# A two-layer attention and expert kernel: the order of the attention end, the last row maxima and the last two units

**Trace summary.** How to read it: one execution, slowest core, us unless ns; L and a number is a source line. 1 busy time by engine, 2 the same in 40 slices (tenths; PEclk the granted TensorE clock), 3 DMA queues, 4 the chain that set the end, 5 groups by cost and what they waited for, 6 DMA issues and landing times.

```text
span 245.4 us, 4539 instructions
## 1 busy us (share of the span) xinstructions
PE 221.4 (90%) x1781; PEld 183.4 (75%) x1781; DVE 168.6 (69%) x350; ACT 137.7 (56%) x292; POOL 42.0 (17%) x33
## 2 busy tenths in 40 slices
PE   2998877899988986999999999999999997989995
PEld 2478744336864864789699878969988996979994
DVE  1586979866679789798918899893279895610122
ACT  2046800772392254487967668795888844584520
POOL 8520057700410000400003140000335000000000
PEclk9999999999999999899999999999999999999999
DMA  6941772170000000000000000000000000000000
GB/s 158 362 187 30 206 201 80 41 304 0 5 1 3 0 0 4 0 1 4 0 3 0 0 4 23 3 0 3 0 1 25 0 0 3 0 23 3 0 3 21
DMA packets 6959, 10.44 MB, mean 43 GB/s; under 512 B 850, under 2 KB 6170, under 8 KB 6682
## 3 DMA queue, kind: packets, MB, share of 16 engines
q1 hardware_dynamic: 6938, 10.15, 13.0%
HBM read 6.43 MB, written 0.52 MB: 28 GB/s over the span
## 4 chain that ended last, share of the span: by engine, by line
PE 55%; DVE 31%; issue 3%; ACT 3%; SPq 3%; DMA 2%; POOL 2%; DVEq 0%; ACTq 0%; POOLq 0%
PE PB L614 20%; DVE nmax L1073 10%; PE PB L508 4%; PE PB L594 4%; PE PB L498 4%; DVE weighted L1158 3%; PE PB L596 3%; PE PB L595 3%; PE PB L480 3%; DVE weighted L1145 3%; SPq L288 3%; DVE early L1119 2%; DVE early L220 2%; POOL early L220 2%; PE PB L413 1%
## 5 line engine op out<-in xcount | busy, mean ns | idle before, releaser
L915 ACT ACTIVATE hT<-PB,early_in 128x256 f32<-128x256 f32 x128 | 50.9, 474 | 29.4 <-PE PB L596 29.1
L614 PE MATMUL PB<-w,hT 128*128 128x128 f32 x512 | 65.1, 277 | 0.4 <-DVE xT L1225 0.4
L614 PEld LDWEIGHTS PB<-w,hT 128*128 128x128 f32 x512 | 60.9, 192 | 2.1 <-issue 0.4
L1073 DVE TENSOR_REDUCE nmax<-PB 128x1 f32<-128x512 f32 x64 | 40.3, 684 | 14.7 <-PE PB L480 14.3
L594 PE MATMUL PB<-x2h,w1h 128*128 128x256 f32 x128 | 40.9, 320 | 2.6 <-ACT hT L915 1.3
L847 ACT ACTIVATE pT<-PB 128x512 f32<-128x512 f32 x64 | 34.7, 594 | 14.9 <-PE PB L498 14.7
L595 PE MATMUL PB<-x2l,w1h 128*128 128x256 f32 x128 | 36.0, 281 | 0.0
L596 PE MATMUL PB<-x2h,w1l 128*128 128x256 f32 x128 | 35.9, 281 | 0.0
L1225 DVE SCALAR_TENSOR_TENSOR xT<-PB,comb,xT 128x128 f32<-128x128 f32 x48 | 14.6, 346 | 25.7 <-PE PB L614 25.3
L594 PEld LDWEIGHTS PB<-x2h,w1h 128*128 128x128 f32 x128 | 24.5, 191 | 6.3 <-ACT hT L915 4.1
L435 PE MATMUL PB<-ones 128*128 128x128 f32 x170 | 25.4, 278 | 0.9 <-DVE parts L1034 0.9
(11 more groups left out here) (146 smaller groups left out, 286.3 us busy)
## 6 DMA issues: line engine op xcount, KB each, us to landing
pT<-in_w SPq DMA_DIRECT2D x1, 2048.0 KB, 10.4
w<-in_w SPq DMA_DIRECT2D x1, 2048.0 KB
hT<-parts SPq DMA_DIRECT2D x12, 128.0 KB, 2.5
qst<-parts SPq DMA_DIRECT2D x6, 128.0 KB, 2.4
kst<-parts SPq DMA_DIRECT2D x6, 128.0 KB, 2.4
late_in<-in_late SPq DMA_DIRECT2D x1, 718.0 KB, 7.1
pT<-in_cut SPq DMA_DIRECT2D x3, 192.0 KB, 6.5
xT<-in_xT SPq DMA_DIRECT2D x2, 256.0 KB, 4.4
```

Source lines behind the costliest of these rows:

```text
L614: last = mm(PB[:, OUTB[e], t * P:(t + 1) * P], hT[:, k % RING, f, t * P:(t + 1) * P], w2[:, e, f, :], start=(f == 0), stop=(f == FT - 1))
L915: go(hT[:, k % RING, f, :], PB[:, HIDB + f // 2, (f % 2) * UT:(f % 2 + 1) * UT], ACT.Gelu_apprx_tanh, bias=early_in[:, EARLY["b1"]][:, e * ...
L1073: v_.tensor_reduce(nmax[:, u, i, h:h + 1], max_psum(u, h, i), AX.X, ALU.max, negate=True).then_inc(s["smax_red"], 1)
```

**Starting point.**

- time, median of 3 runs: 247.32 us (246.93 to 248.32)
- profiled execution: its own time, its span: 247.24 us, 245.4 us
- busy TensorE, VectorE, ScalarE, GpSimd: 221.4, 168.6, 137.7, 42.0 us
- chain that ended last, by engine: PE 55%, DVE 31%, issue 3%, ACT 3%
- granted TensorE clock over the span: 0.993
- key products (L220) on VectorE, on GpSimd, min/median/max: 1357/1358/3730 ns, 2569/2597/3676 ns

**Reference program.**

```python
# layer 0: modulated linear, layernorm, 8-head attention over 512 keys, residual
y  = clip(mod_linear(x, cond_512), -256, 256)
xn = layernorm(y)
q, k, v = (proj of the first 128 >> e channels of xn, e = quarter of the sequence)
a  = softmax(q @ k.T * 128 ** -0.5) @ v
x  = x + y + (a[..., :128 >> e] @ o_w[:m, :m].T + o_b)
# layer 1: per token, 16 "heads" of 8 channels attend to each other ("mixture")
kx = mod_linear(x, cond_512).reshape(2, 512, 16, 8)
mix = softmax(kx @ kx.T / sqrt(8)) @ kx
x2 = mod_linear(mix, cond_512)
# 8 experts, top 2 of the gate
comb = top2_normalised(softmax(x2 @ Wg + bg))
out = x + sum over e of (gelu(x2 @ W1[e] + b1[e]) @ W2[e] + b2[e]) * comb[..., e]
```

**Modification.** It rearranges the instruction lists of all five engines and gives some tiles other PSUM banks; no arithmetic is changed.

- Attention iterations: `mix_back`, `reciprocals`, `mix_out`, `attn_out` and `keys` come before the last three down-projections, with the scores of the next unit's first four heads among them; these are now in the banks of the attention's scores (`PROBB`).
- The key sums of unit v are made at the end of the iteration instead of the start of the next one; the gating of unit c (and in iteration 1 the mixture scores of unit v) follows there too. GpSimd's key products wait for VectorE's (`first_prod`), and `split_x2` comes behind them.
- Iterations 2 and 3: one up-projection ahead of each down-projection, four output banks in turn, the initial output at expert 2.

```diff
+def out_bank(u, e):
+
+    return OUTB[e] if adds_on_pool(u) else (OUTB[0], OUTB[1], PROBB + 1, SMALL)[e % RING]
+
 def max_psum(u, h, i):
     n = (u * H0 + h) * TU + i
-    return PB[:, (HIDB if u == U - 1 and h < GROUP else MAXB) + n % 2, :]
+    return PB[:, (PROBB if u == U - 1 and h < GROUP else MAXB) + n % 2, :]
...
-            pool.wait_ge(s["comb_ok"], c)
+        pool.wait_ge(s["first_prod"], c + 1)
         key_products(pool, TU - 1).then_inc(s["prod_ok"], 1)
...
     second_key_products(0)
-    for c in range(U):
-        u = c - 1
-        if u >= 0 and adds_on_pool(u):
-            add_scaled(u, RING)
-        if splits_on_pool(c):
-            split_x2(c)
-        if u >= 0 and adds_on_pool(u):
-            add_scaled(u, RING + 1)
-            add_scaled(u, RING + 2)
-        if c + 1 < U:
-            second_key_products(c + 1)
-        if u >= 0 and adds_on_pool(u):
-            add_scaled(u, RING + 3)
+    second_key_products(1)
+    for u in range(HALVES):
+        add_scaled(u, RING)
+        second_key_products(u + 2)
+        add_scaled(u, RING + 1)
+        split_x2(u + 1)
+        add_scaled(u, RING + 2)
+        add_scaled(u, RING + 3)
...
         if t == 0:
             pe.wait_ge(s["gelu_ok"], (k + 1) * FT)
-            if k >= 2:
-                free_output(k - 2)
+            if adds_on_pool(u) or (e < 2 and u < U - 1):
+                if k >= 2:
+                    free_output(k - 2)
+            elif u == U - 1 or e >= RING:
+                free_output(k - RING)
+            elif e == RING - 1:
+                pe.wait_ge(s["K2_ok"], U)
         for f in range(FT):
-            last = mm(PB[:, OUTB[e], t * P:(t + 1) * P], hT[:, k % RING, f, t * P:(t + 1) * P], w2[:, e, f, :],
+            last = mm(PB[:, out_bank(u, e), t * P:(t + 1) * P], hT[:, k % RING, f, t * P:(t + 1) * P], w2[:, e, f, :],
                       start=(f == 0), stop=(f == FT - 1))
         if t == TU - 1:
             last.then_inc(s["y2_ps"], 1)
...
             values(v, 1)
             up(u, RING + 1)
             denominators(v)
+            if v + 1 < U:
+                max_scores(v + 1, 0)
             down(u, RING, 0)
-            up(u, RING + 2)
-            down(u, RING, 1)
-            up(u, RING + 3)
             mix_back(c)
-            down(u, RING + 1, 0)
-            if v + 1 < U:
-                pe.wait_ge(s["gelu_ok"], (u + 1) * E * FT)
-                max_scores(v + 1, 0)
-            down(u, RING + 1, 1)
-            mix_out(c)
-            reciprocals(v)
             if v + 1 < U:
                 max_scores(v + 1, 1)
-            down(u, RING + 2, 0)
-            attn_out(v)
-            gate_scores(c)
+            reciprocals(v)
+            up(u, RING + 2)
+            mix_out(c)
             if v + 1 < U:
                 max_scores(v + 1, 2)
-            down(u, RING + 2, 1)
-            keys(v)
-            down(u, RING + 3, 0)
+            down(u, RING, 1)
+            attn_out(v)
             if v + 1 < U:
                 max_scores(v + 1, 3)
-            down(u, RING + 3, 1)
+            up(u, RING + 3, (0,))
+            gate_scores(c)
+            keys(v)
+            up(u, RING + 3, (1,))
+            for e in range(RING + 1, E):
+                if e == E - 1 and v + 1 < U:
+                    pe.wait_ge(s["smax_red"], ((v + 1) * H0 + GROUP) * TU)
+                down(u, e, 0)
+                down(u, e, 1)
...
         else:
+            up(u, 0)
+            up(u, 1)
             down(u, 0, 0)
             down(u, 0, 1)
-            up(u, RING)
-            down(u, 1, 0)
-            down(u, 1, 1)
-            pe.wait_ge(s["init_ok"], u + 1)
-            up(u, RING + 1)
-            for p in range(2 * TU):
-                down(u, 2 + p // TU, p % TU)
-                if p == TU - 1:
-                    up(u, RING + 2)
-            up(u, RING + 3)
-            if c is not None:
-                mix_back(c)
-            for e in range(RING, E):
+            for e in range(1, E):
+                if e + 1 < E - 1:
+                    up(u, e + 1)
+                if e == E - 2 and c is not None:
+                    mix_back(c)
+                if e == START[u]:
+                    start_output(u)
                 down(u, e, 0)
+                if e == START[u] - 1:
+                    if u < U - 1:
+                        free_output(u * E - 1)
+                    combine_rows(u)
+                if e + 1 == E - 2:
+                    up(u, E - 1)
+                if e == E - 2 and c is not None:
+                    mix_out(c)
                 down(u, e, 1)
-                if c is not None:
-                    if e == RING:
-                        mix_out(c)
-                    if e == RING + 1:
-                        gate_scores(c)
+                if e == E - 2 and c is not None:
+                    gate_scores(c)
...
             take_values(v, 0)
             take_values(v, 1)
             gelus(u, RING + 1)
+            spread_reciprocals(v)
+            mix_back(c)
             gelus(u, RING + 2)
+            mix_out(c)
+            scale_output(u, RING)
             gelus(u, RING + 3)
-            scale_output(u, RING)
-            mix_back(c)
-            spread_reciprocals(v)
-            mix_out(c)
+            x2_high(c)
             scale_output(u, RING + 1)
         else:
-            for e in range(RING, E):
+            for e in range(E):
                 gelus(u, e)
+                if e == 2:
+                    combine_rows(u)
+                    start_output(u)
+                    if c is not None:
+                        mix_exp(c)
             if c is not None:
                 mix_back(c)
                 mix_out(c)
+                x2_high(c)
...
+    def sum_keys(t):
+
+        sums = scores[:, t, 0:H1, 0:NR].rearrange("p h r -> p r h")
+        return v_.tensor_reduce(sums, prod[:, t, :, :].rearrange("p r (h d) -> p r h d", d=DH1), AX.X, ALU.add)
+
+    def first_key_sums(u):
+
+        dve.wait_ge(s["K2_ok"], u + 1)
+        key_products(v_, 0).then_inc(s["first_prod"], 1)
+        dve.wait_ge(s["first_prod"], u + 1)
+        chain[0] += 1
+        sum_keys(0).then_inc(s["dve_chain"], 1)
+
+    def second_key_sums(u):
+
+        dve.wait_ge(s["prod_ok"], u + 1)
+        sum_keys(1).then_inc(s["prod_free"], 1)
+        dve.wait_ge(s["prod_free"], u + 1)
+        dve.wait_ge(s["dve_chain"], chain[0])
+
     def key_sums(u):
-        for t in range(TU):
-            if t < TU - 1:
-                dve.wait_ge(s["K2_ok"], u + 1)
-                link(key_products(v_, t))
-            else:
-                dve.wait_ge(s["prod_ok"], u + 1)
-            sums = scores[:, t, 0:H1, 0:NR].rearrange("p h r -> p r h")
-            last = v_.tensor_reduce(sums, prod[:, t, :, :].rearrange("p r (h d) -> p r h d", d=DH1), AX.X, ALU.add)
-            if t < TU - 1:
-                chain[0] += 1
-                last.then_inc(s["dve_chain"], 1)
-        last.then_inc(s["prod_free"], 1)
-        dve.wait_ge(s["prod_free"], u + 1)
+        first_key_sums(u)
+        second_key_sums(u)
...
         c, v = stages(u)
         if v is not None:
             if u:
-                gate_probs(u)
-                gate_top(u)
-                row_max(v, range(4, 5))
-                minus_max(5)
-                row_max(v, range(5, 6))
-                gate_norm(u)
-                gate_combine(u)
-                row_max(v, range(6, H0))
+                row_max(v, range(4, H0))
             else:
                 row_max(v, range(5, H0))
             minus_max(pieces_of(v)[1])
-            key_sums(c)
+            if u == 0:
+                key_sums(c)
...
             if v + 1 < U:
-                row_max(v + 1, range(0, 1))
+                row_max(v + 1, range(0, 2))
             normalise(v)
             if v + 1 < U:
-                row_max(v + 1, range(1, 2))
+                row_max(v + 1, range(2, 3))
             first_residual(v)
+            if v + 1 < U:
+                row_max(v + 1, range(3, 4))
+            take_keys(v)
             gate_logits(c)
+            first_key_sums(v)
+            second_key_sums(v)
             if v + 1 < U:
-                row_max(v + 1, range(2, 3))
-            take_keys(v)
-            if v + 1 < U:
-                row_max(v + 1, range(3, GROUP))
+                gating(c)
+                minus_max(5)
             else:
+                mix_scores(v)
                 gating(c)
         else:
             if c is not None:
-                key_sums(c)
-                mix_scores(c)
                 mix_sums(c)
                 mix_values(c, 0)
-            add_expert(u, 0)
-            add_expert(u, 1)
-            if c is not None:
+                add_expert(u, 0)
+                add_expert(u, 1)
                 mix_values(c, 1)
+                add_expert(u, 2)
                 mix_value_sums(c)
                 mix_normalise(c)
-            add_expert(u, 2)
-            add_expert(u, 3)
```

(27 more changed lines are left out.)

**Outcome.** Change in run time: +2.4%.

The change made the kernel slower: 253.71 us (median of 4 runs, 252.82 to 254.94) against 247.12 us of the kernel before in the same comparison, a ratio of 1.024 (95% interval 1.0192 to 1.0287). Forecast were 244.6 us with a range of 242.0 to 247.0.

A forecast was written before the change was run, and what follows sets the result against it. The prediction took TensorE's matmuls to bound the kernel where the change acts. Last unit -2.6, unit before it -1.4, turns and head +1.3 sum to -2.7 us: 244.6 us, range 242.0 to 247.0.

The forecast's parts named there:

- +1.3 us: Cost side of the sum: about 0.9 us of TensorE waiting at each attention turn, partly paid back, plus 0.2 us at the head.
- the gating taken out of the next unit's start pays most of it back: At the first turn, moving the gating away was to recover most of the 0.9 us TensorE waits for the split.
- 0.9 us of TensorE waiting for the split of x2: At the turn of each attention iteration, TensorE waits about 0.9 us, as GpSimd makes key products (2.60 us) before splitting x2.
- only after VectorE's own product: GpSimd makes its key products (2.60 us) before splitting x2, and starts them only once VectorE's product is done.
- strongest way to end slower: Split held up over 2 us more at both turns, maxima stalling the second iteration's front 2 us: 248.6 us; slower 0.09.
- the mixture's exponential behind the initial output: Iteration 2, ScalarE: exponential about 10.5 us into the unit, a 1.28 us table load each side; next up-projection waits about 2.8 us.
- forecast 31.2 us: Iteration 2, the unit before the last: 26.9 + 1.5 for the mixture + 2.8 of waiting, against 32.6 us: -1.4 us.
- The wait for the Gelu: Iteration 2: the next up-projection waits about 2.8 us because of the exponential and its table loads on ScalarE.
- forecast -2.6 us: Last unit: alternating up- (1.41 us) and down-projections (1.79 us) hides the Gelu waits, 29.5 us becoming 26.9 us.
- the initial output, 1.3 us in the sum: Last two units: the initial output adds about 1.3 us to the 25.6 us of eight up- and down-projections, giving 26.9 us.
- The attention ends were bound by TensorE: Second iteration's attention end: TensorE busy 12.70 of 12.70 us, so pulling pieces forward cannot shorten it, only move waits.
- The head, forecast to lose 0.2 us: Head of the kernel: a loss of 0.2 us, counted within the +1.3 us.

**Why the prediction was wrong.**

The main cause of the measured outcome is the key sums that were pulled ahead, with what was moved along with them: on VectorE the gating that was put behind them, on GpSimd the key products that now wait for VectorE's own product and stand ahead of the split of x2. With these parts put back, and all else of the change kept, the kernel took 247.1 us, 0.997 of before (0.9928 to 1.0011), where the full change took 1.024. The prediction had weighed them at +1.3 us, mostly as a wait for the split of x2; undoing them gave back about 2.7 per cent (0.027 x 247 us = 6.7 us). How the loss divides among them is shown in part only: the gating put back alone gave 1.0151; the split moved ahead, with the gating back and iteration 2 in its old order, gained nothing; GpSimd's wait for VectorE's product was never put back alone; what it cost is read from traces.

**The step that failed: "the gating taken out of the next unit's start pays most of it back."** The prediction counted 0.9 us of TensorE waiting for the split of x2 behind GpSimd's key products at each turn, the change from one iteration to the next, and got that nearly right (0.71 us each). It then took the start of iteration 1 to be relieved, since the gating had left it. But the gating was not done earlier: on VectorE it came to stand after both key sums, and the second of these waits for GpSimd. The maxima of unit 3's last four heads, which TensorE's up-projections in iteration 1 stand behind in program order, came after all that. VectorE's rows in the changed kernel, from the new keys to the first of these maxima:

```profile
134.10 0.69 DVE L1121 TENSOR_TENSOR early<-PB,late_in 128x512 f32<-128x512 f32 x1 [0.23 <-PE PB L548]
...
135.20 1.35 DVE L220 TENSOR_TENSOR early<-early 128x1152 f32<-128x1152 f32 x1
136.59 1.35 DVE L1126 TENSOR_REDUCE early<-early 128x144 f32<-128x1152 f32 x1
139.33 1.35 DVE L1126 TENSOR_REDUCE early<-early 128x144 f32<-128x1152 f32 x1 [1.39 <-POOL early L220]
140.72 0.17 DVE L1205 TENSOR_REDUCE gsum<-gexp 128x2 f32<-128x16 f32 x1
...
144.22 0.17 DVE L1229 TENSOR_TENSOR comb<-gow 128x16 f32<-128x16 f32 x1
...
145.25 2.68 DVE L1086 TENSOR_REDUCE nmax<-PB 128x1 f32<-128x512 f32 x4
```

Product and sum, 1.39 us of waiting for GpSimd, the second sum, the gating from 140.72 to 144.4, the split of the maxima, and only at 145.25 the maxima. TensorE had reached them by 143.76:

```profile
146.00 0.39 PE L479 MATMUL PB<-kst,qst 96*128 96x512 bf16 x1 [2.24 <-DVE nmax L1086]
```

Without the early key sums the gating began at 135.21 and the first of the maxima at 137.60, waiting for TensorE and not the other way round (rows of the run that took 247.1 us):

```profile
135.21 0.17 DVE L1205 TENSOR_REDUCE gsum<-gexp 128x2 f32<-128x16 f32 x1 [3.49 <-ACT gexp L890]
...
137.60 1.29 DVE L1086 TENSOR_REDUCE nmax<-PB 128x1 f32<-128x512 f32 x2 [0.87 <-PE PB L479]
```

The front of iteration 1, up to its first down-projection, took 10.7 us before, 14.2 us with the change, 11.4 us with the gating alone back among the maxima, and 10.9 us with the key sums back too. Over iterations 0 and 1 the parts named above cost about 6.5 us: iteration 0 took 48.2 us without them and 50.4 us with them (both at full clock), iteration 1 42.8 and 47.1 us, about 1.5 us of this by the half clock told below.

**Iteration 0 lost by a step without a price.** Its 2.2 us stood in the sum as 0.9 us of waiting for the split at its end. The prediction did say that GpSimd makes its key products "only after VectorE's own product", but gave this no cost in the middle of an iteration. The key sums of unit 1 stand in iteration 0 where they stood before. With the moved parts put back, GpSimd's product for them ran beside the row maxima and was done before VectorE came to it:

```profile
98.36 2.58 POOL L220 TENSOR_TENSOR early<-early 128x1152 f32<-128x1152 f32 x1 [29.92 <-DVE early L1121]
...
104.43 2.62 DVE L1126 TENSOR_REDUCE early<-early 128x144 f32<-128x1152 f32 x2
```

In the changed kernel it starts behind VectorE's product, and VectorE waits for it between the two sums:

```profile
105.39 1.36 DVE L220 TENSOR_TENSOR early<-early 128x1152 f32<-128x1152 f32 x1
...
106.91 2.57 POOL L220 TENSOR_TENSOR early<-early 128x1152 f32<-128x1152 f32 x1 [37.16 <-DVE early L220]
...
109.52 1.35 DVE L1126 TENSOR_REDUCE early<-early 128x144 f32<-128x1152 f32 x1 [1.39 <-POOL early L220]
```

The mixture that follows on VectorE, and TensorE behind it, came later by this: TensorE began the last three down-projections of iteration 0 at 44.2 us of it, against 42.9 us with the parts put back (both at full clock). That is 1.2 of the 2.2 us; the rest arose at the turn, where the wait for the split was 0.71 us.

With the early key sums kept, the gating back among the maxima and iteration 2 in its old order, the kernel took 1.0106 of before; moving the split of x2 ahead of GpSimd's products in it took the 0.7 us waits away and gained nothing, 1.0147: TensorE then waited 1.23 us for the gating instead. The prediction's own strongest way to end slower, 248.6 us, had two halves. The split held up by over 2 us more did not come (0.71 us at each turn); the stall of 2 us by the maxima behind key sums and gating did (2.24 us). Ending slower was given 9 per cent, and the price was too low because neither the half clock behind the stall nor the wait in iteration 0 was in it.

**What the early key sums were to bring in iteration 2 didn't come.** The prediction saw the mixture's exponential behind the initial output there, and that was right, though it put this about 10.5 us into the iteration: it ran 13.5 us into it (201.39 after 187.90) with the scores ready at 190.48. With the key sums back, it ran 13.7 us into it (192.84 after 179.13) with the scores ready at 189.04, still early. So nothing waited for what had been pulled ahead. ScalarE's rows in the changed kernel:

```profile
199.69 0.38 ACT L900 ACTIVATE xT<-PB 128x256 f32<-128x256 f32 x1 [3.40 <-PE PB L582]
200.10 1.28 ACT L866 ACT_TABLE_LOAD   x1
201.39 0.63 ACT L866 ACTIVATE early<-early 128x512 f32<-128x512 f32 x1
202.04 1.28 ACT L922 ACT_TABLE_LOAD   x1
203.33 1.57 ACT L922 ACTIVATE hT<-PB,early_in 128x256 f32<-128x256 f32 x4
```

**Iteration 2: forecast 31.2 us, measured 33.6 us.** The wait for the Gelu behind these rows was forecast at 2.8 us and measured 2.58 us. What was left out is the clock, about 1.5 of the 2.4 us; another 0.5 us is the initial output, told with iteration 3. Below, the stretches up to the gap, the gap, what follows it, and the rest of iteration 2 in the changed kernel:

```profile
187.90:201.60 13.70, 13.41 (x106) 12.53 (x106) 5.10 (x21) 7.43 (x18) 1.47 (x2) 1.00 0.04 12
201.60:204.30 2.70, 0.12 (x2) 0.08 (x1) 2.11 (x3) 2.67 (x5) 0.00 (x0) 1.00 0.00 0
204.30:208.00 3.70, 3.70 (x19) 3.70 (x20) 3.57 (x6) 2.28 (x6) 0.00 (x0) 0.54 0.00 0
208.00:221.50 13.50, 13.50 (x119) 13.45 (x119) 9.78 (x22) 7.80 (x18) 0.00 (x0) 1.00 0.01 1
```

TensorE stands idle in the second stretch, and in the third it is granted 0.54 of its clock, the lower of its two levels, 1.2 GHz, for nearly all of it. The gap in iteration 1's front was followed by the same. With matmuls on constants in both gaps, all waits kept, the clock stayed at 1.00 and each stage took 1.5 us less (12.7 against 14.2 us, 32.1 against 33.6 us); the time went from 1.024 to 1.0149 of before, with intervals that overlap a little. So of the loss of 6.6 us the half clock had about 2 to 3 us, as a consequence of the two waits. The Trainium skill's page "TensorE: Matmul & The Clock Gate" (Part 1) says that the default state is the throttled one and that activity releases the throttle; the trace agrees at these two gaps, with 0.50 granted in the microseconds after each and 1.00 again behind them.

**Iteration 3: forecast -2.6 us, measured -0.9 us.** The alternation of up and down works: TensorE runs 3.20 us per expert, as priced. Mis-sized were the initial output, 1.3 us in the sum and about 1.8 us in the trace (the transposed gate weights 0.22 us, four matmuls 1.56 us, the same as in the kernel before, where they ran from 220.58 to 222.14), and the start, where the second up-projection waited 0.56 us (about 0.8 us late in all) for a Gelu whose table was still being loaded after the gate's exponential. The rest, about 0.4 us, is not traced to one place.

**What held.** The attention ends were bound by TensorE, and reordering them cost nothing that shows by itself: with the key sums, the gating and GpSimd's order back and iteration 2 in its old order, so with the new attention end, the new banks and the last unit's pipeline alone, the kernel took 0.9942 of before (0.9904 to 0.9981). The head, forecast to lose 0.2 us, lost 0.1 to 0.7 us in the profiles with full clock in it.

**What to carry to other kernels.**

Work that is pulled ahead on an engine that is not the bottleneck is free only if nothing that the bottleneck needs stands behind it in that engine's program order; list what comes next on that engine and who waits for it, before counting what the early work may save. The same holds for a semaphore that lets one engine start its share only after another's: here it took away a start that had been early enough to cost nothing. Ask first whether the consumer of the early result is itself held by something else: here an exponential behind another stage's output kept its place. Price a long wait of the matmul engine with the stretch at half clock that may follow it, here 1.5 us behind each of the waits of 2.24 and 2.58 us.

**What the runs showed of the hardware.**

- The granted clock fell to half after TensorE had been idle for 1.95 us (in iteration 0, before and after), 2.24 us and 2.58 us, and in the head also after waits of 1.49, 1.51 and 1.74 us at 32 us in three profiles. In two others the same wait, 1.63 and 1.70 us long, left the clock full. It did not fall after 1.45 us, nor after the waits of 1.84 to 1.95 us for the mixture in the runs with iteration 2 in its old order, and in seven of the experiments' profiles not after the 1.95 us in iteration 0 either. Equal gaps thus met different fates. In most cases the half clock lasted about 3 to 4 us, once about 6.5 us (after the 2.58 us in the run with the key sums, the gating and GpSimd's order put back).
- The key products on VectorE and GpSimd, one instruction of each, took 1.35 and 2.57 us with GpSimd's put behind VectorE's. Where they had started together before, the one that started second took 3.68 us (GpSimd) or 3.73 us (VectorE), and the other its usual time. The Trainium skill, "SBUF — State Buffer" (Terms), calls the port pair that the two share exclusive, held for the full instruction, with the loser blocked; these durations agree: 2.60 + 1.36 us is close to 3.73 us and the 0.08 us by which VectorE started later. Ordering them by a semaphore made both short and saved nothing: VectorE's second sums waited for GpSimd's product four times, 5.6 us in all, against twice and 2.2 us with the old order put back. In the changed kernel:

```profile
L220 DVE TENSOR_TENSOR early<-early x4: 1351/1354/1358, 65.6 to 182.3; 128x1152 f32<-128x1152 f32 x4
L220 POOL TENSOR_TENSOR early<-early x4: 2572/2572/2574, 67.2 to 183.8; 128x1152 f32<-128x1152 f32 x4
```
